# Scratch copies of queries and keys written by parts and read back as 72 rows by halves of the heads

## The chip, the core and the metric

The kernel runs on one core of a Trainium2 chip. The metric is the device time of one execution in microseconds (us), from the first to the last instruction with what the runtime adds around it. A time is the median of several executions.

## What is computed

The reference is a stack of two adaptive-layernorm blocks on an input of 32 sequences of 256 tokens with 128 features. Each block has an attention and a feed-forward part. The second block's attention, "C" in the kernel, is the part that the change touches. Its core is, cut to what matters (16 heads of 8 features):

```python
q = apply_rope((x @ W_q.T).reshape(B, L, 16, 8), sin, cos)
k = apply_rope((x @ W_k.T).reshape(B, L, 16, 8), sin, cos)
v = (x @ W_v.T).reshape(B, L, 16, 8)
scores = einsum('blhd,bshd->bhls', q, k) / sqrt(8)
out = einsum('bhls,bshd->blhd', softmax(scores), v).reshape(B, L, 128) @ W_o.T
```

The block before it has a plain attention ("A") and a two-layer local attention with feed-forward ("B0" and "B1"); the block's own feed-forward ("D") quantizes to four bits.

## The kernel before

**Lanes and loop.** Two sequences are in work at a time, in two lanes (L = 0 and 1) with buffers of their own. A loop takes two sequences per turn; with what stands before and after it, every lane runs 16 times. Each lane goes through the phases A, B0, B1, C and D of its sequence; the lanes are shifted against each other, so that one lane's core C lies beside the other lane's B1 or D.

**Order.** Nothing is scheduled at run time. For every engine, a string of run lengths in the table `TURNS` says how many steps of lane 0, then of lane 1, then of lane 0 and so on come next. An engine carries out its instructions in that order, and a step that waits for a semaphore holds up all that stands behind it on the engine, of the other lane too. SP issues all the DMAs in its own order.

**Attention C.** Queries and keys come out of a projection as [128 rows, 256 tokens], a row for each head and feature (L1392 and before). In `C.split`, GpSimd (queries, L727 to L735) and VectorE (keys, L1400 to L1408) cut each value into three bfloat16 parts, hi, mid and lo, so that nine products of parts give the exact score. A core step then needs, for a head, 8 features x 9 pairs of parts = 72 rows in 72 partitions, plus three rows for the negated maximum: a stack of 75 rows. The rows have to change partitions, which is done by way of a scratch tensor in DRAM, `bounce`, in the step `C.stack` of SP:

- L655: the constant rows (keys' side) are loaded as soon as the keys' sum exists;
- L659: when all three parts of the keys, then of the queries, exist, each part is written to the scratch tensor as [8 features, 16 heads, 256 tokens], six writes of 64 KB;
- L667: after the three writes of the keys (of the queries), three reads of 24 rows each fill `stacks`. The keys' read takes the three parts one after another, 24 rows of 8 KB. The queries' read takes one part of 8 rows and repeats it three times by a broadcast with stride 0.

TensorE waits for all seven DMAs before the first `max` step (L783), which computes the scores of one head with 75 contracted rows. VectorE takes the maximum of each row (L1204). After eight heads, the step `rows` turns the negated maxima (L791 on TensorE, an eviction on ScalarE), and SP writes them into the stack's first three rows by three DMAs (L677). The step `weights` (L800) computes the same scores transposed with the maximum subtracted, ScalarE takes the exponential, and the step `values` (L814) multiplies with the values. There are 16 `max`, 2 `rows`, 16 `weights` and 8 `values` steps.

**Where the max steps stand on TensorE.** In lane 0: projection of queries and keys and of the values, then of lane 1's core B1 turn 0, scores 1, values 0, turn 1, scores 2, values 1, then max 0 to 2 of lane 0, then turn 2 and scores 3 of lane 1 (L847 is a turn, L830 and L835 are scores, L860 values). In lane 1: the projection stands between weights 6 and 7 of lane 0, the values' projection behind weights 9, and max 0 to 7 stand right behind values 7 of lane 0. The end of lane 0's block, with its transposes (`C.tok`, `C.norm`), the output projection (`C.out`) and the transposes of the next layernorm (`tok.5`), follows in pieces between max 7 and weights 0 of lane 1.

## Time and profile before

| | us |
|---|---|
| median of 3 runs | 5109.63 |
| lowest and highest | 5097.71, 5116.46 |
| the profiled execution | 5108.02 |
| its span (first to last instruction) | 5106.1 |
| TensorE matmul busy | 3829.2 (75%) |
| VectorE busy | 2954.3 (58%) |
| ScalarE busy | 2442.0 (48%) |
| GpSimd busy | 820.6 (16%) |
| DMA (queue of SP), share of 16 engines | 4.8% |

No engine is busy for the whole span. Busy shares are means over phases with different limits; in the views that name waits and in the timelines one sees what an engine waited for, and in the stretches whether another engine worked meanwhile. Engines are named PE (TensorE matmul), PEld (its weight load), DVE (VectorE), ACT (ScalarE), POOL (GpSimd), SP (the DMA queue). A granted clock of 1.00 is 2.4 GHz, 0.50 is 1.2 GHz.

### The profile page before, as it was taken

To read this page: it belongs to the slowest core of one execution; us is meant where nothing else is said; L and a number is where in the kernel's file an instruction comes from. 1 tells how busy PE (TensorE), PEld (TensorE's weight loads), DVE (VectorE), ACT (ScalarE), POOL (GpSimd) and SP (SyncE) were. 2 spreads that over 40 slices of the span, in tenths; PEclk is the share of its full clock that TensorE was granted. 3 is DMA by queue.
4 is the path that set the end of the run, shared out by engine and by line. 5 is a ranking of instruction groups with operands and counts; after the bars stand their busy time and mean duration, and the time that the engine had idled before them with its cause. 6 is when DMAs were issued, how large, how long until landed. Compare 5 with 4: busy or idle time off the path is not lost. (4 is left out here: it accounts for less than half of the span.)

```text
span 5106.1 us, 82121 instructions
## 1 busy us (share of the span) xinstructions
PE 3829.2 (75%) x20833; PEld 2259.4 (44%) x20833; DVE 2954.3 (58%) x8376; ACT 2442.0 (48%) x7044; POOL 820.6 (16%) x968
## 2 busy tenths in 40 slices
PE   4777777777777878778687776777777777786876
PEld 2434444344443444444444443444434444343443
DVE  3556555565565656656556565656556566565654
ACT  2535545355453545545355453554535545454553
POOL 0211102011120211202112021111202112021120
PEclk9878889788897988889788897988979888798987
DMA  2000000000001000000000000000000000000000
GB/s 66 1 28 5 15 17 2 28 4 15 17 1 29 4 25 7 13 17 4 28 5 14 17 3 28 5 15 17 1 28 5 21 11 7 23 4 27 3 14 16
DMA packets 69055, 74.99 MB, mean 15 GB/s; under 512 B 16514, under 2 KB 62956, under 8 KB 63852
## 3 DMA queue, kind: packets, MB, share of 16 engines
q1 hardware_dynamic: 68556, 69.10, 4.8%
q8 instruction: 220, 3.60, 0.3%
q14 instruction: 279, 2.29, 0.1%
HBM read 51.50 MB, written 16.78 MB: 13 GB/s over the span
## 5 line engine op out<-in xcount | busy, mean ns | idle before, releaser
L1039 ACT ACTIVATE probs<-banks,negmax 128x128 f32<-128x128 f32 (+1 forms) x1536 | 626.5, 424 | 403.5 <-DVE negmax L1228 403.5
L1053 ACT ACTIVATE probsT<-banks 128x384 f32<-128x384 f32 (+1 forms) x1056 | 509.8, 526 | 576.4 <-PE banks L847 324.3
L1204 DVE TENSOR_REDUCE neg_c<-banks 128x2 f32<-128x512 f32 x512 | 338.4, 685 | 452.7 <-PE banks L783 440.7
L746 POOL TENSOR_TENSOR probsT<-rz,one_col 128x256 f32<-128x256 f32 x384 | 237.2, 621 | 2235.9 <-DVE rz L1234 2235.9
L783 PE MATMUL banks<-k_heads 75*128 75x256 bf16 x1024 | 256.2, 364 | 343.2 <-DMA k_heads<-bounce 320.3
L847 PE MATMUL banks<-ident,probs 128*128 128x128 f32 x2304 | 362.4, 295 | 191.7 <-DVE qk_sin L1238 181.5
L883 PE MATMUL banks<-wqkv_b,shifted 128*128 128x512 f32 x768 | 411.2, 659 | 49.5 <-DVE shifted L1316 47.8
L1227 DVE TENSOR_REDUCE negmax<-banks 128x1 f32<-128x128 f32 x768 | 219.3, 286 | 394.4 <-PE banks L835 394.1
L709 POOL TENSOR_TENSOR qk_cos<-qk_cos,qk_sin 128x512 f32<-128x512 f32 x256 | 324.3, 1269 | 706.1 <-DVE qk_sin L1335 706.1
L847 PEld LDWEIGHTS banks<-ident,probs 128*128 128x128 f32 x2304 | 272.1, 149 | 305.1 <-issue 257.6
L835 PE MATMUL banks<-kT,qT 64*128 64x128 f32 (+1 forms) x3072 | 392.3, 378 | 0.0
L1238 DVE TENSOR_TENSOR qk_sin<-banks,hT 128x256 f32<-128x256 f32 x384 | 162.6, 424 | 380.5 <-ACT hT L1053 280.0
L860 PE MATMUL banks<-probsT,v_ab 128*64 128x256 f32 (+1 forms) x3072 | 349.9, 350 | 0.0
L1039 ACT ACTIVATION_READ_ACCUMULATOR probs<-banks,negmax 128x1 f32 x1536 | 320.4, 209 | 0.0
L1228 DVE TENSOR_REDUCE negmax<-banks 128x1 f32<-128x256 f32 x768 | 318.4, 415 | 0.0
L783 PEld LDWEIGHTS banks<-k_heads 75*128 75x128 bf16 x1024 | 95.1, 117 | 466.0 <-issue 328.5
L877 PE MATMUL banks<-ident,probsT 128*128 128x128 f32 x896 | 197.8, 312 | 122.5 <-ACT probsT L1053 86.9
L1089 ACT ACTIVATE k_heads<-banks 128x512 f32<-128x512 f32 x256 | 153.0, 597 | 275.2 <-PE banks L883 238.4
L835 PEld LDWEIGHTS banks<-kT,qT 64*128 64x128 f32 x3072 | 223.4, 205 | 137.9 <-issue 137.9
L890 PE MATMUL banks<-hT,w 128*128 128x256 f32 (+1 forms) x768 | 249.8, 487 | 15.9 <-ACT hT L1076 15.7
L860 PEld LDWEIGHTS banks<-probsT,v_ab 128*64 128x64 f32 x3072 | 193.1, 141 | 130.2 <-issue 77.9
L830 PE MATMUL banks<-mask_bf,ident_bf 128*128 128x384 bf16 x768 | 206.9, 354 | 40.6 <-ACT kT L1053 33.5
(172 smaller groups left out, 6994.5 us busy)
## 6 DMA issues: line engine op xcount, KB each, us to landing
k_heads<-bounce SPq DMA_DIRECT2D x192, 192.0 KB
bounce<-probs SPq DMA_DIRECT2D x192, 64.0 KB, 2.1
x_in<-in_x SPq DMA_DIRECT2D x32, 128.0 KB, 2.2
out_x<-x_out SPq DMA_DIRECT2D x32, 128.0 KB, 1.9
k_heads<-neg_rows SPq DMA_DIRECT2D x192, 4.0 KB, 1.7
...
```

The costliest lines, as they stand in the source:

```text
L709: g.tensor_tensor(qk_cos[L][:, u, :], qk_cos[L][:, u, :], qk_sin[L][:, u % 2, :], ALU.add).then_inc(s_rotsum[L], 1)
L746: g.tensor_tensor(spread_rz(L).rearrange("p t (a d) -> p t a d", d=DH), both, one_col[:].unsqueeze(2).unsqueeze(3).broadcast_to([P, NT, 2, ...
L783: last = mm(ps(L, name)[:, t * T:(t + 1) * T], q[:, h, t * P:(t + 1) * P], k[:, h, :], start=True, stop=True)
L835: last = mm(ps(L, f"S{p}.{a}")[:, cols], qT[L][rows, c, t * P:(t + 1) * P], kT[L][rows, c, 0:(t + 1) * P], start=False, stop=True, tile_po ...
L847: last = tp(ps(L, name)[:, n * P:(n + 1) * P], pair_probs[L][:, 2 * (p % 2) + a, n * P:(n + 1) * P], ident[:])
L860: last = mm(acc[DH * a:DH * (a + 1), s * P:T], v_ab[L][:, s, 2 * c + a, :], probsT[L][:, a, s * T:s * T + T - s * P], start=(s == 0), stop ...
L883: mm(ps(L, name)[:, 0:w.shape[-1]], src[:, t * P:(t + 1) * P], w, start=True, stop=True).then_inc(sem_filled(L, name), 1)
L890: last = mm(ps(L, name)[0:w.shape[-1], col:col + T], w, src, start=True, stop=True)
L1039: last = f(pair_probs[L][:, b, cols], ps(L, f"S{p}.{a}")[:, cols], ACT.Exp, bias=negmax[L][:, b, t:t + 1], accum_out=z[L][:, b, t:t + 1])
L1053: f(dst, src, func).then_inc(sem_taken(L, name), 1)
L1204: v.tensor_reduce(neg_c[L][:, C_ORDER[n], :], ps(L, name).rearrange("p (t n) -> p t n", t=NT), AX_X, ALU.max, negate=True).then_inc(sem_ta ...
L1228: v.tensor_reduce(negmax[L][:, b, 1:2], both[:, a, P:3 * P], AX_X, ALU.max, negate=True).then_inc(s_max[L], 1)
```

## The change

The scratch tensor gets three copies of every part: [queries or keys, 3, 3, 128 rows, 256 tokens]. In the queries' half a part's three copies lie next to each other, in the keys' half three apart, so that each half, read in its order, gives the 72 rows of the stack. The rows of queries and keys are reordered by feature, then head (`by_dim` in the weights, `np.repeat` in the rope tables), so that the 128 partitions of a part are written in their order.

`C.stack` is cut into eight steps. Steps 0 to 5 write one part each, as soon as that part exists, in the order of `C_PARTS`: queries' hi, keys' hi, queries' mid, queries' lo, keys' mid, keys' lo; the write repeats its source three times with stride 0 (196,608 bytes each). Step 6 waits for all six writes and reads 72 rows of the first eight heads, for queries and for keys; step 7 does it for the other eight heads. TensorE waits for the first half at max 0 (with the constant rows) and for the second at max 8. The three row DMAs (L677) become one.

`TURNS` is another for every engine. On TensorE the max steps of lane 0 now stand behind lane 1's turn 2 and scores 3. In lane 1 the projection of queries and keys stands behind values 3 of lane 0, the values' projection behind values 7, and behind that come `C.tok`, `C.norm`, `C.out` and `tok.5` of lane 0, and only then max 0 of lane 1. SP has the writes of a lane in a row, then its reads; between steps 1 and 2 of lane 1 stand only steps of lane 0 in which SP issues nothing.

```diff
--- before.py
+++ after.py
@@ -27,6 +27,7 @@
 CSTACK = CROWS + 9 * CDH
 CSLOT = 16
 C_BESIDE = 12
+C_PARTS = [(2, 0, 0), (2, 1, 0), (4, 0, 1), (5, 0, 2), (4, 1, 1), (5, 1, 2)]
 C_ORDER = [CGROUP * g + n for g in range(CGROUPS) for n in (0, 2, 4, 6, 1, 3, 5, 7)]
 DEPTH = 2
 HID = 341
@@ -168,7 +169,7 @@
 BEFORE_B0 = out_phases("A") + norm_phases(1) + rotary_phases(0)
 BEFORE_B1 = out_phases("B0") + geglu_phases(0) + rotary_phases(1)
 BEFORE_C = (out_phases("B1") + geglu_phases(1) + [("x_of_B",)] + norm_phases(4)
-            + [("C.qk",), ("C.v",), ("C.split",), ("C.stack",)])
+            + [("C.qk",), ("C.v",), ("C.split",)] + [("C.stack", n) for n in range(len(C_PARTS) + CGROUPS)])
 
 AFTER_C = [("C.tok",), ("C.norm",), ("C.out",)] + norm_phases(5) + [("D.h",)] + [("D.quant", 0, k) for k in range(4)]
 FP4_PART = ([("D.quant", 0, k) for k in range(4, QSTEPS)] + [("D.xT",), ("D.gate",), ("D.up",)]
@@ -254,73 +255,75 @@
 
 TURNS = {
...
@@ -422,7 +425,7 @@
     neg_parts = per_lane("neg_parts", [P, CGROUPS, 3, 2 * CGROUP], BF16)
     neg_rows = per_lane("neg_rows", [6 * CGROUP, CGROUPS, P], BF16)
     rz_c = per_lane("rz_c", [P, 2 * NT, CGROUP])
-    bounce = [nc.dram_tensor(f"bounce_{L}", (2, 3, CDH, CHEADS, T), BF16, kind="Internal").ap() for L in range(LANES)]
+    bounce = [nc.dram_tensor(f"bounce_{L}", (2, 3, 3, CDH * CHEADS, T), BF16, kind="Internal").ap() for L in range(LANES)]
     ff_h = per_lane("ff_h", [P, NT * FF])
     ff_s = per_lane("ff_s", [P, 2, NT * FF // BLOCK])
 
@@ -484,8 +487,8 @@
     s_hid = lane_sem("s_hid")
     s_qsplit = lane_sem("s_qsplit")
     s_ksplit = lane_sem("s_ksplit")
-    s_bounced = [lane_sem(f"s_bounced{w}") for w in range(2)]
-    s_stack = lane_sem("s_stack")
+    s_bounced = lane_sem("s_bounced")
+    s_stack = [lane_sem(f"s_stack{g}") for g in range(CGROUPS)]
     s_neg = lane_sem("s_neg")
     s_rows = [lane_sem(f"s_rows{g}") for g in range(CGROUPS)]
     s_rzc = lane_sem("s_rzc")
@@ -529,7 +532,7 @@
         return taken[L][place[name][0]]
 
     FIRST_PAIR = {"A": 0, "B0": PAIRS, "B1": 2 * PAIRS}
-    STACK_DMAS = 7
+    STACK_DMAS = [3, 2]
     N_PAIRS = 3 * PAIRS
     N_SOFTMAX = 2 * N_PAIRS
 
@@ -652,19 +655,25 @@
                     "o (t p) e -> p (o t) e", p=P)).then_inc(x_loaded[L], 16)
             elif phase == "C.stack":
                 sp.wait_ge(s_ksplit[L], 5 * i + 1)
-                sp.dma_start(k_heads[L][0:CROWS].rearrange("p a n -> p (a n)"), a["c_rows"]).then_inc(s_stack[L], 16)
-                for done, w in ((s_ksplit, 1), (s_qsplit, 0)):
-                    sp.wait_ge(done[L], 5 * i + 5)
-                    for m in range(3):
-                        sp.dma_start(bounce[L][w, m].rearrange("d h n -> h d n"), parts[L][:, w, m, :]).then_inc(
-                            s_bounced[w][L], 16)
-                for w in (1, 0):
-                    sp.wait_ge(s_bounced[w][L], 48 * i + 48)
-                    for m in range(3):
-                        rows = slice(CROWS + 3 * CDH * m, CROWS + 3 * CDH * (m + 1))
-                        src = bounce[L][w].rearrange("m d h n -> (m d) (h n)") if w else bounce[L][w, m].rearrange(
-                            "d h n -> d (h n)").unsqueeze(0).broadcast_to([3, CDH, CHEADS * T])
-                        sp.dma_start(stacks[L][rows, w].rearrange("p h n -> p (h n)"), src).then_inc(s_stack[L], 16)
+                n, = args
+                if n == 0:
+                    sp.wait_ge(s_ksplit[L], 5 * i + 1)
+                    sp.dma_start(k_heads[L][0:CROWS].rearrange("p a n -> p (a n)"), a["c_rows"]).then_inc(
+                        s_stack[0][L], 16)
+                if n < len(C_PARTS):
+                    done, w, m = C_PARTS[n]
+                    sp.wait_ge((s_qsplit, s_ksplit)[w][L], 5 * i + done)
+                    rows = bounce[L][w, m] if w == 0 else bounce[L][w, :, m]
+                    sp.dma_start(rows.rearrange("r p n -> p r n"), parts[L][:, w, m, :].unsqueeze(1).broadcast_to(
+                        [P, 3, T])).then_inc(s_bounced[L], 16)
+                    return
+                if n == len(C_PARTS):
+                    sp.wait_ge(s_bounced[L], 16 * len(C_PARTS) * (i + 1))
+                g = n - len(C_PARTS)
+                heads = slice(CGROUP * g, CGROUP * (g + 1))
+                for w in range(2):
+                    sp.dma_start(stacks[L][CROWS:CSTACK, w, heads, :], bounce[L][w].rearrange(
+                        "a b (d h) n -> (a b d) h n", h=CHEADS)[:, heads, :]).then_inc(s_stack[g][L], 16)
             elif phase == "x_out":
                 sp.wait_ge(*is_taken(L, i, "out"))
                 sp.dma_start(out[bass.ds(LANES * i + L, 1)].rearrange("o (t p) e -> p (o t) e", p=P),
@@ -673,9 +682,8 @@
         def core_step(L, i, core, part, n):
             if part == "rows":
                 sp.wait_ge(*is_taken(L, i, f"CN{n}"))
-                for m in range(3):
-                    sp.dma_start(stacks[L][m:m + 1, 0, CGROUP * n:CGROUP * (n + 1), :],
-                                 neg_rows[L][2 * CGROUP * m:2 * CGROUP * (m + 1), n, :]).then_inc(s_rows[n][L], 16)
+                sp.dma_start(stacks[L][0:CROWS, 0, CGROUP * n:CGROUP * (n + 1), :], neg_rows[L][:, n, :]).then_inc(
+                    s_rows[n][L], 16)
 
         def pair_step(L, i, core, part, p):
             return
@@ -776,8 +784,9 @@
             if part == "max":
 
                 name, h = f"CS{n}", C_ORDER[n]
-                if n == 0:
-                    pe.wait_ge(s_stack[L], 16 * STACK_DMAS * (i + 1))
+                if n % CGROUP == 0:
+                    g = n // CGROUP
+                    pe.wait_ge(s_stack[g][L], 16 * STACK_DMAS[g] * (i + 1))
                 pe.wait_ge(*is_free(L, i, name))
                 for t in range(NT):
                     last = mm(ps(L, name)[:, t * T:(t + 1) * T], q[:, h, t * P:(t + 1) * P], k[:, h, :],
@@ -794,7 +803,7 @@
 
                 name, h = f"CT{n}", C_ORDER[n]
                 if n % CGROUP == 0:
-                    pe.wait_ge(s_rows[n // CGROUP][L], 48 * (i + 1))
+                    pe.wait_ge(s_rows[n // CGROUP][L], 16 * (i + 1))
                 pe.wait_ge(*is_free(L, i, name))
                 for s in range(NT):
                     last = mm(ps(L, name)[:, s * T:(s + 1) * T], k[:, h, s * P:(s + 1) * P], q[:, h, :],
@@ -1494,8 +1503,8 @@
 
     fr = np.exp(f(-np.log(10000.0)) * np.arange(0, CDH, 2, dtype=f) / f(CDH)).astype(f)
     ang = (pos * fr).astype(f)
-    cosc = np.tile(np.repeat(np.cos(ang).T, 2, 0), (CHEADS, 1))
-    sinc = np.tile((np.stack([-np.sin(ang), np.sin(ang)], -1).reshape(T, CDH)).T, (CHEADS, 1))
+    cosc = np.repeat(np.repeat(np.cos(ang).T, 2, 0), CHEADS, 0)
+    sinc = np.repeat((np.stack([-np.sin(ang), np.sin(ang)], -1).reshape(T, CDH)).T, CHEADS, 0)
     s = f(CDH ** -0.5)
     c["c_rope"] = np.stack([cosc * s, sinc * s, cosc, sinc]).astype(f)
     ones = np.full((CROWS, CHEADS * T // 2), 0x3F803F80, np.uint32).view(f)
@@ -1509,7 +1518,8 @@
 
     x = {k: np.asarray(v) for k, v in inputs.items()}
     w = x["L0_attn_Wqkv"].reshape(HEADS, 3, DH, P).transpose(1, 0, 2, 3).reshape(3 * INNER, P)
-    swap = np.arange(P) ^ 1
+    by_dim = np.arange(P).reshape(CHEADS, CDH).T.reshape(-1)
+    swap = by_dim ^ 1
     return {
         "x": x["L0_attn_x"],
         "wqkv_a": w.T,
@@ -1519,7 +1529,7 @@
         "ln_g": x["L0_ffn_ln_g"], "ln_b": x["L0_ffn_ln_b"], "b1": x["L0_ffn_b1"], "b2": x["L0_ffn_b2"],
         "c_t": np.stack([x["L0_c"].T, x["L1_c"].T]),
         "wmod": np.stack([x["L0_wmod"], x["L1_wmod"]]),
-        "w_c": np.stack([x["L1_attn_W_q"].T, x["L1_attn_W_q"][swap].T, x["L1_attn_W_k"].T,
+        "w_c": np.stack([x["L1_attn_W_q"][by_dim].T, x["L1_attn_W_q"][swap].T, x["L1_attn_W_k"][by_dim].T,
                          x["L1_attn_W_k"][swap].T, x["L1_attn_W_v"].T, x["L1_attn_W_o"].T]),
         "w_gate": x["L1_ffn_w_gate"], "w_up": x["L1_ffn_w_up"], "w_down": x["L1_ffn_w_down"],
     }
```

## Rows read from the trace of the kernel before

**Rows 1.** Mean granted TensorE clock of the span (per core: span, clock).
```profile
core 0: 5106.1 us, clock 0.860
```

**Rows 2.** Waits, whole span: engine, line, waited for: us in total, times, longest.
```profile
PE banks L783 <- DMA k_heads<-bounce: 320.3, 32, 12.5
```

**Rows 3.** Timeline of the DMA queue SP: start, us, line, transfer, count.
```profile
272.83 0.28 SPq L655 DMA_DIRECT2D k_heads<-in_c_rows  x1
275.76 3.85 SPq L659 DMA_DIRECT2D bounce<-probs  x6
280.12 3.59 SPq L667 DMA_DIRECT2D k_heads<-bounce  x6
...
330.58 0.29 SPq L655 DMA_DIRECT2D k_heads<-in_c_rows  x1
...
590.20 0.30 SPq L655 DMA_DIRECT2D k_heads<-in_c_rows  x1
...
905.50 0.29 SPq L655 DMA_DIRECT2D k_heads<-in_c_rows  x1
```

**Rows 4.** Timeline, lane 0, 271 to 299 us (in brackets: idle before, releaser).
```profile
271.44 0.82 PE L847 MATMUL banks<-ident,probs 128*128 128x128 f32 x6
...
275.01 0.71 DVE L1408 TENSOR_TENSOR probs<-qk_c,probs 128x256 bf16<-128x256 f32 x1
...
283.29 1.55 PE L860 MATMUL banks<-probsT,v_ab 128*64 128x256 f32 x8
...
293.07 1.03 PE L783 MATMUL banks<-k_heads 75*128 75x256 bf16 x4 [8.23 <-DMA k_heads<-bounce]
...
294.86 1.54 PE L847 MATMUL banks<-ident,probs 128*128 128x128 f32 x6
...
296.97 1.65 PE L835 MATMUL banks<-kT,qT 64*128 64x128 f32 x8
```

**Rows 5.** Timeline, lane 1, 326 to 362 us.
```profile
326.92 1.99 PE L890 MATMUL banks<-hT,w_c 128*128 128x256 f32 x8 [0.51 <-ACT hT L1076]
...
336.65 1.06 PE L814 MATMUL banks<-probs,v_c 128*32 128x256 f32 x8
...
349.88 1.03 PE L783 MATMUL banks<-k_heads 75*128 75x256 bf16 x4 [12.17 <-DMA k_heads<-bounce]
...
350.53 5.47 DVE L1204 TENSOR_REDUCE neg_c<-banks 128x2 f32<-128x512 f32 x8 [17.32 <-PE banks L783]
...
355.06 1.06 PE L877 MATMUL banks<-ident,probsT 128*128 128x128 f32 x4
...
361.00 0.69 PE L877 MATMUL banks<-ident,yT 128*128 128x128 f32 x2 [0.23 <-DVEq L1426]
```

**Rows 6.** Stretches of 1 us: busy us by engine, granted clock, DMA share, GB/s.
```profile
289.00:290.00 1.00, 0.00 (x0) 0.00 (x0) 0.00 (x0) 0.00 (x0) 0.00 (x0) 0.50 0.18 74
...
335.00:336.00 1.00, 1.00 (x10) 0.57 (x10) 0.00 (x0) 0.56 (x2) 0.00 (x0) 1.00 0.44 114
...
339.00:340.00 1.00, 0.00 (x0) 0.00 (x0) 0.00 (x0) 0.00 (x0) 0.00 (x0) 0.83 0.87 213
...
345.00:346.00 1.00, 0.00 (x0) 0.00 (x0) 0.00 (x0) 0.00 (x0) 0.00 (x0) 0.50 0.18 74
```

**Rows 7.** DMA issues: transfer, count, KB each, median us to landing.
```profile
bounce<-probs SPq DMA_DIRECT2D x192, 64.0 KB, 2.1
...
out_x<-x_out SPq DMA_DIRECT2D x32, 128.0 KB, 1.9
...
k_heads<-neg_rows SPq DMA_DIRECT2D x192, 4.0 KB, 1.7
```

**Rows 8.** Groups by line: busy us, mean ns | idle before, releasers.
```profile
L800 PE MATMUL banks<-k_heads 75*128 75x256 bf16 x1024 | 194.7, 301 | 43.3 <-ACT probsT L1053 17.9 <-DMA k_heads<-neg_rows 15.6 <-ACT probs L1053 9.4
```

**Rows 9.** Stretches of 5 us in a later iteration (columns as in 6).
```profile
625.00:630.00 5.00, 2.45 (x16) 1.21 (x16) 4.11 (x16) 2.18 (x5) 0.00 (x0) 0.98 0.10 27
630.00:635.00 5.00, 4.67 (x12) 3.14 (x13) 2.53 (x7) 3.23 (x6) 0.00 (x0) 0.50 0.00 0
```

More of the change, by code:

```diff
@@ L256 @@
     "sync": {
-        "start": "1 1 2 2 2 1 3 1 3 1 1 1 5 1 4 1 1 2 9 2 8 5 1 1 1 1 1 2 1 1 8 1 3 1 1 2 4 3 5 1 3 1 1 1 1 1",
-        "loop": "69 67 4 26 9 2 68 76 7 1 40 14 1 12",
+        "start": (
+            "0 1 1 1 1 1 1 1 2 1 2 1 2 1 4 3 1 3 2 1 2 1 2 1 2 1 4 1 5 2 1 1 1 2 1 2 3 1 1 2 3 1 2 1 17 1 1 2 6 1 "
+            "2"
+        ),
+        "loop": "60 66 6 25 24 2 44 4 15 6 2 9 6 46 48 47",
         "end": (
[4 rows of a table removed]
[4 rows of a table added]
         ),
@@ L266 @@
     "tensor": {
-        "start": "0 2 2 2 4 1 5 2 2 2 1 1 2 6 2 2 1 1 2 3 5 1 2 2 1 1 2 3 1 2 4 1 11 1 13 1 9",
+        "start": "0 1 1 1 2 1 1 4 1 2 2 1 1 3 1 3 9 3 3 1 3 1 1 2 3 2 4 1 1 1 1 1 1 1 3 2 11 1 9 1 9 1 2",
         "loop": (
[4 rows of a table removed]
[5 rows of a table added]
         ),
         "end": (
[4 rows of a table removed]
[4 rows of a table added]
         ),
@@ L281 @@
     "scalar": {
-        "start": "0 1 3 2 1 1 1 1 1 1 2 2 4 1 1 2 1 2 1 1 2 1 3 1 1 2 1 1 2 3 2 1 1 1 2 3 1 2 4 2 6 1 7 1 15 1 7",
+        "start": "2 4 1 1 2 1 1 1 1 2 1 1 2 2 1 2 1 1 6 4 4 1 3 1 1 2 3 2 3 1 4 3 5 1 4 1 8 1 9 1 5 1 2",
         "loop": (
[4 rows of a table removed]
[4 rows of a table added]
         ),
         "end": (
[4 rows of a table removed]
[4 rows of a table added]
         ),
@@ L296 @@
     "vector": {
-        "start": "0 2 1 1 5 1 4 2 1 3 2 2 4 1 2 1 1 1 1 1 2 6 1 1 2 1 1 1 1 1 2 3 1 2 2 1 6 1 1 1 28 1 1",
+        "start": "0 1 2 2 2 5 1 2 3 2 3 1 6 1 2 1 1 1 1 1 1 4 1 1 2 1 1 1 2 1 5 1 1 2 1 1 4 1 2 1 15 1 2 1 9 1 2",
         "loop": (
[4 rows of a table removed]
[4 rows of a table added]
         ),
         "end": (
[4 rows of a table removed]
[4 rows of a table added]
         ),
@@ L311 @@
     "gpsimd": {
-        "start": (
-            "1 1 1 2 1 1 4 3 2 2 1 1 2 1 1 1 1 1 1 1 3 2 1 1 2 1 2 2 1 1 3 2 1 1 1 1 1 2 4 1 1 1 5 1 13 2 7 1 6 1 "
-            "3"
-        ),
+        "start": "2 1 3 1 2 1 3 2 4 1 1 2 1 4 2 2 3 2 3 1 2 1 1 2 1 1 2 4 3 1 5 1 2 1 5 2 7 1 5 1 10 1 1 1 1",
         "loop": (
-            "10 12 1 6 1 5 2 2 1 2 1 1 9 6 3 2 3 5 3 1 3 5 2 8 1 2 70 7 1 3 2 6 4 22 16 21 2 1 20 5 1 25 2 8 13 "
-            "33 4 3 11 3 4 1 5 2 1 1 2"
+            "6 11 1 1 4 4 1 2 2 1 1 3 4 3 9 4 3 2 3 3 23 23 3 10 25 2 16 3 12 1 11 30 35 1 3 26 3 27 3 16 10 4 1 "
+            "4 2 10 1 4 3 1 4 2 5 1 3 2 3 2 3 1 2 1"
         ),
         "end": (
[3 rows of a table removed]
[4 rows of a table added]
         ),
```

64 rows, old and new, of the table TURNS are left out of this document.

## The prediction

> **What bounds the kernel now.** I read the clock of the span first, 0.860 on the mean, so a part of the work runs at the lower of its two levels [rows 1], then the list of waits. TensorE waits 32 times, once per lane and iteration, for the stack that the read-back DMAs fill: 320.3 us in all [rows 2]. The DMA queue's own timeline gives the period: the constant rows of lane 0 are issued at 590.20 and again at 905.50, so an iteration lasts 315.3 us [rows 3], and 320.3 / 16 = 20.0 us of each is this wait.
>
> Idle time costs only where nothing else runs, so I read the stretches around it next: from 289 to 290 us, and again from 345 to 346, TensorE, VectorE, ScalarE and GpSimd are all at zero, while the DMA moves 74 GB/s at a share of 0.18 of its 16 engines [rows 6]. That is 2.9 engines. The whole core stands still while about three DMA engines work. The timelines show where: in lane 0 TensorE ends its last work at 283.29 + 1.55 = 284.84 and goes on at 293.07, 8.23 us later [rows 4]; in lane 1 it ends at 336.65 + 1.06 = 337.71 and goes on at 349.88, 12.17 us later [rows 5]. So what ends the wait is the second half of the chain split, scratch write, read back.
>
> **Why the read is slow.** The reads of the queries' parts broadcast one eight-row block three times, so the outermost size of their source is 3; the reads of the keys' parts have 24. The tail at 74 GB/s lasts about as long as the three query reads need alone: 3 x 196,608 bytes / 74 GB/s = 8.0 us. One engine then gives 74 / 3 = 24.6 GB/s.
>
> The Trainium skill has a rule for this (DMA: Bandwidth & Descriptors, "Why a DMA increments its semaphore by 16 and not by 1"): a DMA of this kind runs on the largest number of engines up to 16 that divides the slowest dimension of both sides. By that rule, the trace agrees: 3 gives the 2.9 engines seen. It gives 12 engines for the new 72 rows, and an estimate of 590 KB / (12 x 24.6) = 2.0 us for half a stack, against the 2.8 us I take below: 0.8 us earlier, which would change lane 1 alone, by at most 0.8 x 16 = 13 us. The same rule speaks against the merged row DMA: 3 rows against 48 give three engines.
>
> **The change part by part.** I count from the issue of the constant rows (lane 0: 272.83).
>
> *Writes.* Six of 64 KB become six of 196,608 bytes (1.18 MB), each issued as soon as its part exists. An issue takes 3.85 / 6 = 0.64 us [rows 3], so the last starts at 0.3 + 5 x 0.64 = 3.5 us. The last part exists at 275.01 + 0.71 = 275.72 [rows 4], that is 2.9, so it doesn't delay it. Before, the first write was issued only at 275.76. Size alone costs little: 128 KB in 512-byte runs lands in 1.9 us, 64 KB in 2.1 [rows 7]. Six in a row are bound by their rate. Bounds: 114 GB/s, which the old writes reached, and 213, the most the DMA shows around the stack [rows 6]: 10.3 or 5.5 us. I take 5.5, because the lower row is no limit of the engines: 65,536 bytes per 0.64 us are 102 GB/s, what the queue offered. With the data starting at 1.0 and 0.5 us to be acknowledged, the writes are in at 7.0 (slow: 11.8).
>
> *Reads.* Two DMAs of 72 rows for the first eight heads, two for the rest, 590 KB per half. Bounds: 74 GB/s as in the tail, 213 as in the stretch at a share of 0.87 [rows 6]: 8.0 or 2.8 us. I take 2.8, since 72 rows are not a broadcast of 3. With 1.7 us, what the smallest transfer needs to land [rows 7], the first half is there at 7.0 + 1.7 + 2.8 = 11.5 us, the second at 14.3. TensorE needs the second only eight max steps later, and VectorE takes 5.47 / 8 = 0.68 us for each [rows 5]: 5.5 us cover 2.8.
>
> *Lane 0.* The first half lands at 272.83 + 11.5 = 284.3. TensorE reached the wait at 284.84; the new order also puts turn 2 and scores 3 of lane 1 ahead of it, work that took from 294.86 to 296.97 + 1.65 = 298.62, 3.8 us, in the old one [rows 4]. The cover is 0.5 + 3.8 us: the 8.2 us go entirely. The next in line is VectorE with its max reductions.
>
> *Lane 1.* The new order moves the projection of queries and keys behind weights 7 to 9 and values 2 and 3. It ended at 328.91 and values 7 at 337.71 [rows 5]. Two value steps at 1.06 [rows 5] and six matmuls at 0.301 [rows 8] are 3.9 us, less the projection of the values, which moves out; I take 3.5. So the constant rows go out at 330.58 + 3.5 = 334.1 and the first half lands at 345.6. TensorE gets there later too, since the end of lane 0's block (its transposes, the output projection, the next transposes) now stands ahead: from 355.06 to 361.69 these took 6.6 us [rows 5], which with about 1 us for the eviction and the values' projection ahead of them gives 337.71 + 7.6 = 345.3. A wait of 0.3 us is left. VectorE's reductions then start about 5.0 us earlier than 350.53. By the old order the first half would land at 342.1, a saving of 7.8 us. I take 6.5, because the moved block also leaves the later stretch.
>
> *Clock.* After the standstill lane 0 works at half clock (1.2 of 2.4 GHz): six transposes take 1.54 us there, 0.82 at 271.44 [rows 4]. Without it I count 1.0 us of the chain; bounds 0 and 1.4 (twice the 0.7). For lane 1 I count none: in the next iteration the clock is 0.50 from 630 on after a stretch with TensorE busy 2.45 of 5 us and no standstill [rows 9], and the new block ahead of the max steps is as sparse.
>
> *Row DMAs.* Three become one, twice per lane. The wait for them is 15.6 us in all [rows 8], 1.0 per iteration, so more can't be gained. Two issues saved are 1.3 us. Against that, 48 runs of 256 bytes on few engines: 128 runs land 0.4 us later than the smallest DMA [rows 7], so twice as many per engine cost about 0.8. Net gain 0.5; bounds -0.8 and 1.0.
>
> *The rest.* The tables and the order of weight rows cost nothing on the chip: same sizes, loaded once. Two waits on the stack instead of one, and waits on single parts on SP: behind them in SP's queue stand only the same lane's next transfers, and nobody else's, since the next input load and the other lane's row DMAs come after in time in the new order also. The order of all engines elsewhere is rewritten too; I cost that at nothing, with a bound of 2 us per iteration either way, 0.7% of 295 us in which I see no reason for a sign.
>
> Sum per iteration: 8.2 + 6.5 + 1.0 + 0.5 = 16.2 us, times 16 = 259. The profiled execution took 5108 us, 2 us off the median of the three runs, so this stands for the median too: 5108 - 259 = 4849.
>
> **The rivals.** *Writes become the limit.* At 114 GB/s the writes are in at 11.8 and the first half at 16.3: lane 0 waits 289.1 - 288.6 = 0.5 us, lane 1 resumes at 350.4, as late as before. Left is 8.2 - 0.5 - 0.5 us, so 7.2 x 16 = 115: 4993 us. For it: three times the bytes, in runs of 512 bytes. Against it: rows 7, where size hardly shows.
>
> *The clock comes back too.* If half clock goes with the standstills alone, lane 1's steps gain as lane 0's do. With both waits fully gone (20.0), 1.4 for lane 0 and seven steps of 0.3 to 0.7 us in lane 1, about 3, it is 24.4 x 16 = 390: 4718 us. For it: 0.50 begins inside the standstill [rows 6]. Against it: rows 9.
>
> *The reads stay on few engines: slower.* If the 72 rows aren't spread, half a stack takes 590 / 49 = 12.0 us on two engines. It lands at 20.7: lane 0 waits 4.9, lane 1 resumes at 354.8, 4.9 later than before; and each second half comes 12.0 - 5.5 = 6.5 us late. 8.2 - 4.9 - 4.9 - 13 = -14.6, times 16: 5342 us. It decides from about three engines down, where (74 GB/s, landing at 16.7) 8.2 - 0.9 - 0.9 - 5 leaves nearly nothing. Then the change doesn't do what it says. For it: the old reads did run so. Against it: only the broadcast has 3.
>
> **How the numbers follow.** Forecast 4849 us, chance 0.60; its own costs reach from 4770 (2 us per iteration from the order, 1.3 more from lane 1, the clock's and rows' upper bounds) to 4930. Writes limit: 0.17. Clock back: 0.14. Few engines: 0.05. The remaining 0.04 is an order that eats the gain, within 0.5%. The range runs from 4720 to 5000: it takes in the first two rivals, and leaves out the last two and the outer half of the clock case, less than 2 in 10. A measurement of this kernel can tell about 0.5% from no change, 25 us. Faster by more: 0.60 + 0.17 + 0.14 = 0.91; within: 0.04; slower: 0.05.
>
> **What would show it.** The wait of the max matmuls for the stack, 320.3 us, should fall under 40. An iteration should last near 299 us. The DMA should show no stretch at a share of 0.18, and a read stretch well over 74 GB/s, ending some 11 to 12 us after the constant rows are issued. TensorE should be at full clock in lane 0's max steps, and at half in a part of lane 1's. If the wait is gone and the time is not, the order is to blame; if a wait of over 5 us is left, the writes or reads are slower than their rows.

## The result

| | before | after |
|---|---|---|
| median, us | 5113.05 | 4686.07 |
| lowest and highest | 5097.71, 5121.82 | 4682.16, 4690.09 |
| span of the profiled execution | 5106.1 | 4682.1 |
| TensorE matmul busy | 3829.2 | 3766.3 |
| TensorE's waits for other engines and DMAs, sum | 1265.1 | 895.3 |
| of these: for the stack | 320.3 | 31.9 |

The ratio of after to before is 0.9168, 95% interval 0.9143 to 0.9192: 427 us less, where the prediction had 259 less. The time fell 34 us below the lower end of the range.

Span, matmul time and waits fit together: 424 us of span are 63 us of matmul time (the same 20833 matmuls) and 370 us of waits, less 9 between them. Of the waits 288 are the stack's and 15 the rows' (15.6 to 0.2, below), which the prediction both priced; the other 66 it did not.

**After, the stack's wait.** The clock of the span is now 0.890 ([rows 1]: 0.860). The list of waits over the span (engine, line, waited for: us in total, times, longest):

```profile
PE banks L792 <- DMA k_heads<-bounce: 31.9, 15, 2.8
...
PE banks L809 <- DMA k_heads<-neg_rows: 0.2, 1, 0.2
```

The 32 waits of [rows 2] are now 15, one in each turn of the loop, of 2.1 us on the mean, all of them lane 1's. The wait for the rows fell from the 15.6 of [rows 8] to 0.2.

**After, the DMA queue** (as [rows 3]: start, us, line, transfer, count), lane 0 and lane 1 of one turn, and the lane 0 of the next:

```profile
540.50 0.29 SPq L661 DMA_DIRECT2D k_heads<-in_c_rows  x1
540.93 3.36 SPq L667 DMA_DIRECT2D bounce<-probs  x6
546.98 1.56 SPq L675 DMA_DIRECT2D k_heads<-bounce  x4
...
590.25 0.27 SPq L661 DMA_DIRECT2D k_heads<-in_c_rows  x1
590.65 3.52 SPq L667 DMA_DIRECT2D bounce<-probs  x6
596.34 1.56 SPq L675 DMA_DIRECT2D k_heads<-bounce  x4
...
828.62 0.30 SPq L661 DMA_DIRECT2D k_heads<-in_c_rows  x1
```

The writes start with the constant rows, not 2.9 us behind them. The first read goes out when all writes are in: 6.5 us (lane 0) and 6.1 us (lane 1) after the constant rows; the prediction had 7.0.

**After, TensorE at the two waits** (as [rows 4] and [rows 5]; the first two lines are lane 1's scores 3 and lane 0's max 0 and 1, the others the end of lane 0's block and max 0 of lane 1):

```profile
555.33 1.38 PE L844 MATMUL banks<-kT,qT 64*128 64x128 f32 x8
556.64 0.61 PE L792 MATMUL banks<-k_heads 75*128 75x256 bf16 x4
...
592.96 1.06 PE L823 MATMUL banks<-probs,v_c 128*32 128x256 f32 x8
593.95 0.71 PE L978 MATMUL banks<-w_c,hT 128*128 128x128 f32 x4
594.79 0.65 PE L886 MATMUL banks<-ident,probsT 128*128 128x128 f32 x4
596.49 0.43 PE L886 MATMUL banks<-ident,normed 128*128 128x128 f32 x2 [1.05 <-DVE normed L1426]
597.48 1.22 PE L899 MATMUL banks<-qk_sin,w_c 128*128 128x256 f32 x2 [0.55 <-ACT qk_sin L1062]
599.35 0.68 PE L886 MATMUL banks<-ident,yT 128*128 128x128 f32 x2 [0.66 <-DVEq L1435]
601.60 0.61 PE L792 MATMUL banks<-k_heads 75*128 75x256 bf16 x2 [1.57 <-DMA k_heads<-bounce]
```

Lane 0 has no wait, and its max steps run at full clock: four matmuls in 0.61 us, where [rows 4] has 1.03. Lane 1 waits 1.57 us. Its first half lands 601.60 - 590.25 = 11.35 us after the constant rows; the prediction had 11.5.

**After, stretches of 1 us** around the writes of lane 0 and the reads of lane 1 (as [rows 6]: busy us of PE, PEld, DVE, ACT, POOL, clock, DMA share, GB/s):

```profile
543.00:544.00 1.00, 0.07 (x1) 0.07 (x2) 1.00 (x6) 0.35 (x2) 0.61 (x1) 1.00 1.04 287
544.00:545.00 1.00, 1.00 (x10) 0.62 (x10) 0.15 (x1) 1.00 (x7) 0.00 (x0) 1.00 1.04 299
...
600.00:601.00 1.00, 0.03 (x1) 0.00 (x0) 0.74 (x5) 0.12 (x1) 0.00 (x0) 0.50 0.79 254
601.00:602.00 1.00, 0.40 (x2) 0.13 (x2) 0.48 (x3) 0.39 (x2) 0.00 (x0) 0.50 0.77 213
602.00:603.00 1.00, 0.30 (x2) 0.10 (x2) 0.96 (x4) 0.00 (x0) 0.00 (x0) 0.50 0.73 205
```

The writes fill all 16 engines at 287 to 299 GB/s, the reads run at shares of 0.73 to 0.79 with 205 to 254 GB/s (0.83 and 0.61 in the two stretches ahead of these, 0.75 on the mean of the five). The tail at a share of 0.18 in [rows 6] is gone. Half clock is left in lane 1's stage.

### The profile page after: what moved, and what is told of

It reads as the page before. It is cut to its first block and busy times, and to the rows that moved or that the text cites. A ratio compares the mean times of both kernels' runs of the same rounds, so it can differ in the third digit from the quotient of the medians.

```text
span 4682.1 us, 82305 instructions
## 1 busy us (share of the span) xinstructions
PE 3766.3 (80%) x20833; PEld 2213.4 (47%) x20833; DVE 2934.0 (63%) x8376; ACT 2448.2 (52%) x7044; POOL 834.8 (18%) x968
## 5 line engine op out<-in xcount | busy, mean ns | idle before, releaser
L856 PE MATMUL banks<-ident,probs 128*128 128x128 f32 x2304 | 366.6, 295 | 167.7 <-DVE qk_sin L1247 115.3
L844 PE MATMUL banks<-kT,qT 64*128 64x128 f32 (+1 forms) x3072 | 380.8, 369 | 0.0
L869 PE MATMUL banks<-probsT,v_ab 128*64 128x256 f32 (+1 forms) x3072 | 360.0, 358 | 0.0
L792 PE MATMUL banks<-k_heads 75*128 75x256 bf16 x1024 | 253.4, 352 | 79.5 <-DVE neg_c L1213 45.3
L886 PE MATMUL banks<-ident,probsT 128*128 128x128 f32 x896 | 192.9, 304 | 103.2 <-ACT probsT L1062 57.6
L1072 ACT ACTIVATE rstd<-mean_var,eps_col 128x2 f32<-128x2 f32 x192 | 56.6, 295 | 376.4 <-DVE mean_var L1273 374.1
L892 PEld LDWEIGHTS banks<-wqkv_b,shifted 128*128 128x128 f32 x768 | 141.8, 203 | 195.4 <-issue 105.2
L839 PE MATMUL banks<-mask_bf,ident_bf 128*128 128x384 bf16 x768 | 201.0, 346 | 20.9 <-ACT kT L1062 16.9
```

What stands on the lines that cost most here:

```text
L792: last = mm(ps(L, name)[:, t * T:(t + 1) * T], q[:, h, t * P:(t + 1) * P], k[:, h, :], start=True, stop=True)
L844: last = mm(ps(L, f"S{p}.{a}")[:, cols], qT[L][rows, c, t * P:(t + 1) * P], kT[L][rows, c, 0:(t + 1) * P], start=False, stop=True, tile_po ...
L856: last = tp(ps(L, name)[:, n * P:(n + 1) * P], pair_probs[L][:, 2 * (p % 2) + a, n * P:(n + 1) * P], ident[:])
L869: last = mm(acc[DH * a:DH * (a + 1), s * P:T], v_ab[L][:, s, 2 * c + a, :], probsT[L][:, a, s * T:s * T + T - s * P], start=(s == 0), stop ...
L892: mm(ps(L, name)[:, 0:w.shape[-1]], src[:, t * P:(t + 1) * P], w, start=True, stop=True).then_inc(sem_filled(L, name), 1)
```

## The experiments

So the landing of the transfers is where the prediction has it, and the fall is 168 us larger than it says. The theory (O): the rest comes from the order of the engines, which was costed at nothing. The rival (T): the transfers and the standstills are worth more than their rows. The kernel before had medians of 5097 to 5113 us beside the several experiments, so the ratios to it are compared where a per cent matters.

### 1. The new transfers in the old order

The kernel after with the old table `TURNS`; the eight steps of `C.stack` stand in a row where the one step stood. SP's loop, for example:

```diff
-        "loop": "60 66 6 25 24 2 44 4 15 6 2 9 6 46 48 47",
+        "loop": "76 67 4 26 9 2 68 83 7 1 40 14 1 12",
```

> The changed transfers (writes by parts with three copies, 72-row reads by halves, merged row DMAs) with the old order of every engine; the eight steps of the stack stand where the old single one stood. Theory T (the transfers alone make the gain, the order only follows them): close to the changed kernel, 4690 to 4720 us. Theory O (the order adds a part of its own): the wait of lane 0 is gone, in lane 1 about 4 us are left (the first half lands 11.3 us after the constant rows, that is at 341.9, and TensorE is there at 337.7), so 8.2 + 8.0 us and up to 2 of the clock per iteration, 16 to 18 x 16 = 260 to 290 us less than before: 4820 to 4850 us.

Measured: 4827.2 us, ratio 0.9474 (0.9445 to 0.9504); before was 5097.4 on that chip. The waits over the span:

```profile
PE banks L809 <- DVE qk_sin L1200: 182.5, 158, 2.2
PE banks L839 <- ACT probsT L1015: 87.1, 94, 2.1
PE banks L839 <- DVE normed L1242: 79.5, 89, 2.9
PE banks L745 <- DMA k_heads<-bounce: 73.1, 18, 4.7
```

O holds. The transfers alone give 270 us, close to the 259 of the forecast. What is left of the stack's wait in the loop is lane 1's, 4.5 us per turn; lane 0 has none even in the old order. The first three waits are as large as before (181.5, 86.9 and 75.0 us there); in after the same three are 115.3, 57.6 and 67.3. Other waits rose in after (for `probs` from 9.0 to 51.7 us, for `neg_c` from 21.8 to 45.3), so only the sum of them all tells.

### 2. The old transfers in the new order

The counterpart: the kernel before with the new table, the eight steps of `C.stack` drawn together at the place of the first.

```diff
-        "loop": "69 67 4 26 9 2 68 76 7 1 40 14 1 12",
+        "loop": "60 66 1 25 22 2 44 3 17 9 6 46 48 47",
```

> The old transfers and scratch layout with the new order of every engine; one step of the stack where the new first one stands. Theory T: the order is worth only what it covers of the wait: in lane 0 the 3.8 us of turn 2 and scores 3, in lane 1 the 4 us by which TensorE arrives later than the landing moves, so 7 to 8 us per iteration, 4985 to 5000 us. Theory O: over that, some 4 us per iteration more from work that lies better elsewhere: 4920 to 4940 us. If the two parts add up, its gain and that of the kernel with new transfers and old order sum to 424 us; if the order is only the cover of the wait, they sum to more.

Measured: 4922.1 us, ratio 0.9656 (0.9626 to 0.9685). The stack's wait:

```profile
PE banks L738 <- DMA k_heads<-bounce: 214.1, 31, 10.9
```

The order alone gives 175 us, inside O's range (4920 to 4940) and below T's (4985 to 5000). Together the two halves make 270 + 175 = 445 of the 427 that the whole change gives, by the ratios 8.7% of 8.3%, so they add up within the intervals. The stack's wait fell by 106 us (320.3 to 214.1); how much of the 175 that brought isn't shown, since a wait and the time don't fall alike (experiment 3).

### 3. Only the end of lane 0's block ahead of lane 1's max 0

Experiment 1 with one move in the loop, on TensorE, VectorE and ScalarE: lane 0's `C.tok`, `C.norm`, `C.out` and `tok.5` come before lane 1's max 0, as in after. TensorE's loop in part:

```diff
-... 10 1 1 16 1 3 1 1 1 1 1 6 2 1 1 1 3 ...
+... 10 1 1 8 4 19 2 1 1 1 3 ...
```

> The new transfers in the old order (4827 us), with one move in the loop, on all engines: lane 0's C.tok, C.norm, C.out and tok.5 before lane 1's max 0. Nothing else of the new order. What is left of the old order's stack wait is lane 1's, about 4.6 us in each of 15 turns. Theory 1, this cover is one part of the gain of the new order and the rest lies in other places: 15 x 2.5 to 4.6 = 38 to 69 us less, 4755-4790, with the other waits of TensorE (turn for qk_sin 182 us, transposes for probsT 87 us) as in the old order. Theory 2, this move is all that the new order brings in the loop: 15 x 7.9 = 119 us less, 4700-4720. Theory 3, a hole moved to another place: 4815-4840.

Measured: 4812.0 us, ratio 0.9418 (0.9385 to 0.9450). The stack's wait fell from 73.1 to 9.0 us, and the time by 15 us, or 29 by the ratios. The timeline of TensorE at the moved block:

```profile
621.82 1.06 PE L776 MATMUL banks<-probs,v_c 128*32 128x256 f32 x8
623.65 0.65 PE L839 MATMUL banks<-ident,probsT 128*128 128x128 f32 x4 [0.77 <-ACT probsT L1015]
625.36 0.43 PE L839 MATMUL banks<-ident,normed 128*128 128x128 f32 x2 [1.05 <-DVE normed L1379]
626.34 0.69 PE L852 MATMUL banks<-qk_sin,w_c 128*128 128x256 f32 x2 [0.55 <-ACT qk_sin L1015]
627.69 0.43 PE L839 MATMUL banks<-ident,yT 128*128 128x128 f32 x2 [0.66 <-DVEq L1388]
627.96 1.00 PE L745 MATMUL banks<-k_heads 75*128 75x256 bf16 x4
```

The block is a chain that goes to another engine and back four times: 0.77 + 1.05 + 0.55 + 0.66 = 3.0 us of its 5.1 are idle. The hole is filled with another hole. The result lies between theory 1, which wanted 38 to 69 us, and theory 3; theory 2, that this move is the whole gain of the loop, has fallen.

### 4. The old order in the loop alone

To find the place, the loop was exchanged as a whole, then in halves. First: start and end section as in after, the old order in the loop.

```diff
-        "loop": "60 66 6 25 24 2 44 4 15 6 2 9 6 46 48 47",
+        "loop": "76 67 4 26 9 2 68 83 7 1 40 14 1 12",
```

(start and end strings stay as in after, unlike experiment 1)

> The kernel after with the old order in the loop alone; the start and the end section have the new order. By the intervals between the loads of the constant rows the new order is worth 16 us ahead of the first of them, 15 x 7.9 = 119 us in the loop and about 6 us in the end section: 4800-4810 if these parts add up. If the gain hangs on the whole order (a lag between the lanes set up in the start section and kept in the loop), the old loop inherits it or loses more: outside 4790-4820.

Measured: 4812.6 us, ratio 0.9419 (0.9390 to 0.9448): a little above the 4810 that were expected, inside the bounds at which the parts add up. Start and end section are worth 15 us by the medians and 28 by the ratios. The first constant rows are issued at 265.56, not at 272.10, in a stretch of the program in which no stack is waited for.

### 5. The new order in the first part of the loop, and in the second

The loop is cut at lane 0's projection `C.qk` and lane 1's turn 0 of block B1, a point that the old and the new order pass alike. Ahead of it stand lane 0's block B1 and lane 1's block B0 (not, as the expectation says, both blocks of both lanes); behind it lane 0's core C beside lane 1's core B1, then lane 1's C, D, the next block A and lane 0's next B0. SP's loop strings, first part new, then second part new:

```diff
-        "loop": "60 66 6 25 24 2 44 4 15 6 2 9 6 46 48 47",
+        "loop": "57 63 19 4 4 26 9 2 68 83 7 1 40 14 1 12",
```

```diff
-        "loop": "60 66 6 25 24 2 44 4 15 6 2 9 6 46 48 47",
+        "loop": "57 63 3 3 6 25 24 2 44 4 15 6 2 9 6 46 48 47",
```

> The kernel after; in the loop, the new order up to lane 0's projection C.qk (blocks B0 and B1 of both lanes, no stack in them), the old order from there on (core C, D and block A). Start and end section as after. The old order in the whole loop gave 4813 us, the new one 4686. By the intervals between landmarks, the stretch from lane 1's output projection of A to lane 0's constant rows fell by 6.4 us per turn (107.8 to 101.4) and the rest by 2.2. Theory: three quarters of the order's gain are in the blocks B, where nobody waits for the stack: 4705-4730. Rival: the order's gain is made around the stack waits and only shows later: 4770-4800.

> The counterpart: old order in the loop up to lane 0's C.qk, new order from there on (core C with the end of lane 0's block ahead of lane 1's max 0, D, block A). Theory: 15 x 2.2 us less than the old loop's 4813, 4765-4795, although the wait for the stack falls from 76 to about 30 us. Rival, the gain is made around the stack: 4700-4725.

Measured: first part 4719.9 us, ratio 0.9250 (0.9224 to 0.9276); second part 4777.1 us, ratio 0.9357 (0.9334 to 0.9380). Both lie where the theory put them: 92.7 and 35.5 us less than the old loop, 128 together; after has 127 less.

The timelines of TensorE and SP give the same by stages. One landmark is lane 1's output projection of block A (tile `wo_a`), the other the issue of lane 0's constant rows. The means over 13 turns, in us; the busy time and the clock are from a view of each of these stretches:

| | wo_a of lane 1 to constant rows of lane 0 | matmul busy, clock | constant rows to wo_a of lane 1 | matmul busy, clock | period |
|---|---|---|---|---|---|
| before | 107.9 | 86.8, 0.89 | 204.0 | 150.8, 0.85 | 311.8 |
| new transfers, old order | 107.8 | 86.9, 0.89 | 186.2 | 148.9, 0.89 | 294.1 |
| old order in the loop | 107.7 | 86.8, 0.89 | 186.3 | 148.6, 0.89 | 294.1 |
| first part new | 101.6 | 83.7, 0.93 | 186.2 | 148.5, 0.89 | 287.8 |
| second part new | 106.3 | 85.0, 0.90 | 184.1 | 150.6, 0.87 | 290.4 |
| after | 101.5 | 83.5, 0.93 | 184.0 | 150.3, 0.87 | 285.4 |

The transfers act in the second stretch alone (204.0 to 186.2), the order mostly in the first (107.7 to 101.5), and the gains of the halves add up. In the first stretch the DMA is all but idle. One such stretch of each kernel follows (columns as above); single turns differ, in after from 99.9 to 103.5 us, and the one shown is near the mean. Before:

```profile
798.06:905.50 107.44, 86.09 (x433) 53.06 (x434) 70.56 (x205) 59.39 (x166) 28.24 (x29) 0.89 0.01 1
```

The old order in the loop:

```profile
743.00:850.51 107.51, 86.16 (x434) 53.14 (x436) 70.63 (x206) 59.38 (x166) 28.32 (x29) 0.89 0.00 1
```

The first part new:

```profile
739.23:840.90 101.67, 84.36 (x434) 52.93 (x436) 70.90 (x206) 59.47 (x166) 29.35 (x29) 0.92 0.00 1
```

After:

```profile
1585.79:1687.22 101.43, 83.71 (x430) 52.14 (x432) 70.22 (x205) 59.23 (x164) 29.15 (x29) 0.92 0.00 1
```

The same matmuls (a few records are missing), the same work of VectorE and ScalarE, a DMA share of 0.00 to 0.01. By the means, half of the 6.1 us is matmul time at a higher clock (86.8 to 83.7) and half is idle time (20.9 to 18.0). TensorE's waits in the stretch of the old loop,

```profile
PE banks L809 <- DVE qk_sin L1200: 4.8, 4, 2.1
PE banks L921 <- DVE k_heads L1335: 3.8, 3, 2.8
PE banks L839 <- DVE normed L1242: 2.9, 2, 2.6
PE banks L845 <- DVE shifted L1278: 2.8, 2, 2.6
```

and in that of the first part new:

```profile
PE banks L845 <- DVE shifted L1278: 3.8, 3, 2.3
PE banks L921 <- DVE k_heads L1335: 3.0, 2, 1.9
...
PE banks L809 <- DVE qk_sin L1200: 2.6, 3, 1.0
...
PE banks L839 <- DVE normed L1242: 0.4, 1, 0.4
```

Three of these waits for VectorE fell by 5.5 us together, and others rose: that for `shifted` by 1.0, those for `probsT` and `xT` from 1.0 and nothing to 2.0 and 1.9. The idle time of the two turns is 107.51 - 86.16 = 21.4 and 101.67 - 84.36 = 17.3 us. This is a reading of one turn. That the order ahead of the cut makes this gain is shown; which of the many exchanged steps brings which part, and why the clock is higher there, was not tried.

### 6. What the clock is worth

The kernel before, with useless matmuls between projection and max 0, so that TensorE is busy in its wait. In a first try 14 and 22 of them (lane 0 and 1), in a second 8 and 12 (the profile records each as two):

```diff
+                    pe.wait_ge(*is_free(L, i, name))
+                    for _ in range((8, 12)[L]):
+                        mm(ps(L, name)[:, 0:2 * T], ident[:], wqkv_b[:, 0, 0:2 * T], start=True, stop=True)
                     pe.wait_ge(s_stack[L], 16 * STACK_DMAS * (i + 1))
```

> The kernel before, with matmuls of no use (128x512 f32, into the bank that the first max step overwrites) put between the last work and the wait for the stack, 14 in lane 0 and 22 in lane 1, about as long as the wait. Order, transfers and landing stay. Theory C (half clock after the standstill costs about 3 us per iteration and more): the granted clock stays at 1.00 over the waits, and the time falls by 40 to 70 us, to 5040 to 5070. Rival (what follows the wait is bound by VectorE and by handing over, not by TensorE's clock): less than 15 us, 5095 to 5115.

> The kernel before, with 8 (lane 0) and 12 (lane 1) useless matmuls of 128x512 on TensorE between projection and max 0, so that the engine is busy in most of its wait for the stack and they end before the transfers land (0.88 us each at half clock in the longer try of this: 7.0 and 10.6 us at most, against waits of 8.2 and 12.5 us). The transfers and the order are those of before. Theory that the idle time costs clock as well: the max steps and what follows run at 1.00 instead of 0.50 and the time falls by 40 to 70 us, to 5035-5070. Rival (the clock is not what the wait costs, or the spare matmuls give back as much as they take): less than 15 us of change, 5085-5125.

Measured: the first 5302.2 us, ratio 1.0396. It can't answer the question: the useless matmuls took longer than the wait. TensorE's timeline in lane 0:

```profile
283.26 12.47 PE L782 MATMUL banks<-wqkv_b,ident 128*128 128x512 f32 x28
295.57 0.60 PE L786 MATMUL banks<-k_heads 75*128 75x256 bf16 x4
```

Max 0 follows them at 295.57, where the wait ended at 293.07 [rows 4]. The second 5087.8 us, ratio 0.9963 (0.9942 to 0.9984), about 19 us less. The same place in its timeline:

```profile
284.18 7.25 PE L782 MATMUL banks<-wqkv_b,ident 128*128 128x512 f32 x16
292.29 0.61 PE L786 MATMUL banks<-k_heads 75*128 75x256 bf16 x4 [0.85 <-DMA k_heads<-bounce]
293.46 0.39 PE L786 MATMUL banks<-k_heads 75*128 75x256 bf16 x2 [0.57 <-DVE neg_c L1207]
293.87 0.87 PE L850 MATMUL banks<-ident,probs 128*128 128x128 f32 x6
```

The mechanism is there: after a busy wait the max steps run at full clock, and the turn behind them takes 0.87 us in place of 1.54 [rows 4]. The mean clock of the span rose from 0.860 to 0.895, in part because the waits themselves are now busy. But the time fell by only 19 / 16 = 1.2 us per turn, between both theories. The 1.0 of the forecast is near it, but was for lane 0 alone, and here both lanes' max steps start at full clock. The faster matmuls run into VectorE: TensorE's wait for `neg_c` rose from 21.8 us in all to 40.4.

### 7. Nine query reads without the broadcast

The kernel before; each of the three query reads, a broadcast of 3, cut into three plain reads of eight rows.

```diff
-                        src = ... bounce[L][w, m].rearrange("d h n -> d (h n)").unsqueeze(0).broadcast_to([3, CDH, CHEADS * T])
-                        sp.dma_start(stacks[L][rows, w].rearrange("p h n -> p (h n)"), src).then_inc(s_stack[L], 16)
+                            for r in range(3):
+                                mine = slice(CROWS + 3 * CDH * m + CDH * r, CROWS + 3 * CDH * m + CDH * (r + 1))
+                                sp.dma_start(stacks[L][mine, w].rearrange("p h n -> p (h n)"), bounce[L][
+                                    w, m].rearrange("d h n -> d (h n)")).then_inc(s_stack[L], 16)
```

> The kernel before, where each of the three query reads (one block of eight rows, repeated three times by a stride of 0) is three reads of eight rows; same bytes, same source. Theory E (the repeat puts a read on three DMA engines): the tail at a share of 0.18 is gone, the queries are there when the nine are issued (9 x 0.6 us) plus about 2, some 4 us per wait earlier, 8 us per iteration: about 4980 us. Rival (the read is slow for what it reads, freshly written scratch): the tail stays, time within 15 us of before.

Measured: 5059.9 us, ratio 0.9924 (0.9898 to 0.9950). The stack's wait fell from 320.3 to 266.3. The end of the reads in lane 0, in stretches of 1 us:

```profile
284.00:285.00 1.00, 0.00 (x0) 0.00 (x0) 0.00 (x0) 0.00 (x0) 0.00 (x0) 0.50 0.55 115
285.00:286.00 1.00, 0.00 (x0) 0.00 (x0) 0.00 (x0) 0.00 (x0) 0.00 (x0) 0.50 0.49 123
286.00:287.00 1.00, 0.00 (x0) 0.00 (x0) 0.00 (x0) 0.00 (x0) 0.00 (x0) 0.50 0.10 25
```

The share of 0.18 is gone, so the broadcast of 3 did hold the reads on three engines. But the gain is 38 us where some 120 were expected: eight rows reach shares of about 0.5, at 115 to 123 GB/s, or 13 to 16 GB/s per engine, where the three engines of [rows 6] gave 24.6 each; and the nine issues take 2.97 us. So 2.7 to 3.1 times the share gave 1.6 to 1.7 times the rate; why, no run shows.

### 8. Late writes, one wait, three row DMAs

Three parts of the change, each undone in the kernel after. All six writes wait until the three parts of their tensor exist:

```diff
-C_PARTS = [(2, 0, 0), (2, 1, 0), (4, 0, 1), (5, 0, 2), (4, 1, 1), (5, 1, 2)]
+C_PARTS = [(5, 0, 0), (5, 1, 0), (5, 0, 1), (5, 0, 2), (5, 1, 1), (5, 1, 2)]
```

> The kernel after with all six writes of a lane held until all three parts of their tensor exist, as before the change. If lane 1's landing sets its max 0 (a wait of 1.57 us is left there) and the early writes are what brings the landing forward, it lands about 1.7 us later in each of 16 turns: 4700-4720, with the wait for the stack up from 32 to about 55-60 us. If the writes start early for nothing, because the last part sets the landing anyway: 4680-4692, wait unchanged.

Measured: 4691.0 us, ratio 0.9177 (0.9147 to 0.9207), no difference that can be told from after. The reads of lane 1 go out 601.13 - 593.65 = 7.5 us after the constant rows instead of 6.1, and the wait for the stack is 46.7 us in all instead of 31.9. The DMA queue:

```profile
593.65 0.27 SPq L661 DMA_DIRECT2D k_heads<-in_c_rows  x1
...
601.13 1.56 SPq L675 DMA_DIRECT2D k_heads<-bounce  x4
```

The early writes bring lane 1's reads forward by 1.4 us (1.7 expected), and the time moves by less than can be told.

Both halves awaited at max 0:

```diff
-                if n % CGROUP == 0:
-                    g = n // CGROUP
-                    pe.wait_ge(s_stack[g][L], 16 * STACK_DMAS[g] * (i + 1))
+                if n == 0:
+                    for g in range(CGROUPS):
+                        pe.wait_ge(s_stack[g][L], 16 * STACK_DMAS[g] * (i + 1))
```

> The kernel after with both halves of the stack awaited at max 0. The first half of lane 1 lands 1.6 us after TensorE asks for it; the second half comes 1.5 to 2.8 us behind it (590 KB at 205 to 299 GB/s are 2.9 to 2.0 us). If landing sets lane 1's max 0: the stack's wait goes from 32 to 55-75 us, and the time to 4710-4730. If, as with the late writes (wait up by 15 us, time by 5), a later max 0 is mostly taken up by slack behind it: 4686-4700.

Measured: 4738.9 us, ratio 0.9272 (0.9251 to 0.9293), 53 us more. TensorE at lane 1's max 0 in the timeline:

```profile
615.46 0.61 PE L792 MATMUL banks<-k_heads 75*128 75x256 bf16 x2 [4.82 <-DMA k_heads<-bounce]
```

The wait of lane 1 is 3.25 us longer there than in after, 70.1 us in all (31.9 in after), and the time grows by even more. The split by halves of the heads is worth 53 us, a part of the change that the forecast didn't price by itself (its landings, 11.5 and 14.3 us, imply 2.8 x 16 = 45).

Three row DMAs again:

```diff
-                sp.dma_start(stacks[L][0:CROWS, 0, CGROUP * n:CGROUP * (n + 1), :], neg_rows[L][:, n, :]).then_inc(
-                    s_rows[n][L], 16)
+                for m in range(3):
+                    sp.dma_start(stacks[L][m:m + 1, 0, CGROUP * n:CGROUP * (n + 1), :],
+                                 neg_rows[L][2 * CGROUP * m:2 * CGROUP * (m + 1), n, :]).then_inc(s_rows[n][L], 16)
```

> The kernel after with the three row DMAs again in the place of one. The prediction's term: 0.5 us per iteration between -0.8 and 1.0, so 8 us more, 4673 to 4702. The wait for the rows on TensorE goes from 0.2 us back towards 15.6 us if the merge removed it; if it is the order that removed it, it stays under 4 us and the time within 5 us of 4686.

Measured: 4706.7 us, ratio 0.9215 (0.9195 to 0.9236), 21 us more. The interval begins just above the end of that of after (0.9192), so the difference is there and its size is loose. The wait for the rows over the span:

```profile
PE banks L810 <- DMA k_heads<-neg_rows: 29.1, 31, 2.0
```

## Why the prediction was right and wrong

**The step that failed** is the last term of the sum: "The order of all engines elsewhere is rewritten too; I cost that at nothing, with a bound of 2 us per iteration either way, 0.7% of 295 us in which I see no reason for a sign." The order is worth 4827 - 4686 = 141 us (156 by the ratios). In the loop it is 8.6 us per turn, over four times the bound: 6.3 in the first stretch, which has no stack in it, and 2.4 in the second. Start and end section bring 15 to 28 us more. The trace of before had what was needed for a better bound: in the stretch in which the stack plays no part TensorE is idle for 107.9 - 86.8 = 21.1 us of each turn on the mean and runs at a clock of 0.89, and TensorE's waits that are neither the stack's nor the rows' sum to 929 us, 58 per iteration. A table rewritten as a whole could draw on all of that. Neither the size nor the sign could be read off; the range should have been open downwards by several us per iteration, and upwards as well.

**The transfers' sum held.** 8.2 + 6.5 + 1.0 + 0.5 = 16.2 us per iteration; the second stretch fell by 17.8 (204.0 to 186.2) with the transfers alone. Those ran in the old order, for which the text has 7.8 us in lane 1 and not 6.5, so 17.5 in sum; that the 259 us lie as near to the 270 is in part luck. The parts:

- *Lane 0*: 8.2 of 8.2, and in the old order too, so that the added cover of 3.8 us was not needed.
- *Lane 1*: by the old order the text has a saving of 7.8 us; there the wait went from 12.2 on the mean to 4.5. So the landing was right. The 6.5 of the new order can't be separated from the order's own 2.4 us, but experiment 3 shows that the cover moved ahead of max 0 is worth 1 to 2 us per turn where it removes a wait of 4. In after, 1.57 us of wait are left in place of 0.3, since the block ahead of max 0 takes TensorE 6.0 us (594.02 to 600.03) and not 7.6.
- *Landing*: 11.35 against 11.5 us, by luck, from two errors that cancel. Lane 1's writes were in after 6.1 us (7.0 in the sum): they ran at 281 to 299 GB/s from 592 to 595, over the bound of 213. The 0.5 us for acknowledging in that sum stands in no row, and no run shows it by itself. The reads took 601.60 - 596.34 = 5.3 us to land (1.7 + 2.8 in the sum): all four go out within 1.56 us, so those of the second half run beside the first.
- *Clock*: 1.0 forecast for lane 0, 1.2 for both lanes by the busy wait; the matmul time of the second stretch fell by 1.9 us in experiment 1 (150.8 to 148.9). Lane 0's half clock did not begin with the standstill: in before a turn takes 1.54 us already at 278.98, behind a wait of 2.16 us for `qk_sin`. The standstill kept it there: in experiment 1 a turn takes 1.54 us too, at 572.01, but max 0 follows without a wait at 577.89 and takes 0.61. In after, lane 1's max steps are at half clock, as forecast, from 598 to 621 us.
- *Row DMAs*: 0.5 forecast with an upper bound of 1.0, "more can't be gained", since the wait was 15.6 us in all. Undoing the merge cost 21 us, 1.3 per iteration, though by the intervals a value under the bound isn't excluded. The bound was taken from a trace in which TensorE waited 15.6 us for the rows; in the new order with three DMAs it waits 29.1. That the merged DMA runs on three engines no run shows.

The Trainium skill's rule on the slowest dimension (DMA: Bandwidth & Descriptors, "Why a DMA increments its semaphore by 16 and not by 1") gives 12 engines for 72 rows, three quarters of 16. By that rule, the trace agrees: the reads' share is 0.75 on the mean from 598 to 603. The estimate of 2.0 us for half a stack, which takes 24.6 GB/s for every engine, doesn't hold: 205 to 254 GB/s on 12 engines are 17 to 21 each.

Two numbers of the prediction are off without bearing on the argument: the costs that it lists for the lower end of its own reach add up to 4782, not 4770; and its period of 315.3 us is that of one turn, where the mean is 311.8.

**The rivals.** The writes didn't become the limit. The reads were spread. The clock did not come back in lane 1. The time fell near the clock rival's 4718, but not by its mechanism: lane 1's stage is still at 0.50, and the matmul time fell by 3.3 us per turn in the stretch without a stack (86.8 to 83.5) and by only 0.5 in the one with it (150.8 to 150.3).

**What would show it.** The wait under 40 us, the share of 0.18 gone, the landing and the two lanes' clocks came out as written. The iteration did not: 285.4 us, not 299 (the mean period less 16.2 would be 295.6, and the transfers alone gave 294.1). That this line failed where the others held pointed to the order.
